# A fused tokenizer, attention and expert layer on one core: maxima and copies in turn, the value product by pairs, the third projection ahead of the last turning, ranks ahead of biases, and the gate first in the last pass

## The chip, the cores and the metric

The kernel runs on one core of a Trainium2 chip. The metric is device time in microseconds (us) of one execution; lower is better.

## What is computed

The input is 32 images of 3x96x96 and 32 texts of 77 tokens of width 256. The reference, cut to what matters here:

```python
h = layernorm(layernorm(patches(x)) @ W_proj + b_proj)      # 36 image tokens of width 256
h = concat([cls, h]) + pos_emb;  h = concat([h, txt])       # 114 tokens per image
q, k, v = split(layernorm2(h) @ w_qkv)                      # 16 heads of 64, rotary q and k
h = h + (softmax(q @ k.T / 8) @ v) @ w_out
f = layernorm(h)                                            # the expert layer reads this
s = softmax(f @ gate_w.T) + gate_b                          # 16 experts in 4 groups
# best 2 groups by the sum of their best two; best 2 experts in those
y = sum(weight_e * ((silu(f @ We1[e] + be1[e]) * (f @ We3[e] + be3[e])) @ We2[e] + be2[e]))
z = (silu(f @ ws1 + bs1) * (f @ ws3 + bs3)) @ ws2 + bs2
out = h + y + z
```

## The kernel before

Five engines each run a program of their own, written out by hand in the order of the code, and wait for one another on semaphores: TensorE (PE), VectorE (DVE), ScalarE (ACT), GpSimd (POOL), and SyncE (SP), which only issues transfers. The order of the work is that order of the code; nothing reorders it. First the patches become image tokens. Then eight passes (`body(g, prepare)` on every engine) take four images each, and every pass but the last (`prepare` true) also prepares the next group's normalisation, queries, keys and values. Last comes the expert stage: 72 tiles of rows from lists by expert, and a sum.

Results of PE lie in eight PSUM banks. `pe_bank_schedule` lists, in the order of use, which piece goes to which bank. PE may write a piece only when the bank's piece before it has been taken (`claim`), and readers wait until it is full (`await_full`). The order in that list and the order of the code must agree, so a piece that is moved changes what its bank waits for.

A pass, per image b of four, goes like this on PE: `scores(b)` into banks 0 to 3, one for every quarter r of the heads; on DVE `row_max`, on ACT `softmax_exp` (which frees the bank), on DVE `row_reciprocal`, on POOL `normalise`; on PE `turn_probs(b)`, which transposes the probabilities quarter by quarter into banks 5 and 4 in turn; `take_probs` copies each out of its bank (on DVE for images 0 to 2, on ACT for image 3); `attend(b)` on PE multiplies them with the values, 16 heads into banks 6 and 7; ACT and DVE split the result into two half precision parts (`take_oT`, `split_heads`); `project_heads(b)` on PE projects them into bank 4 ("wo"), and `add_attention(b)` on DVE adds that to the tokens and frees the bank.

PE's code starts an image's scores ahead of the turnings of the image before. For image 0, DVE does the four maxima of image 1 and then the four copies of image 0. `attend` waits for all four copies. For the last image PE ran `turn_probs(3)`, `project_heads(2)`, `attend(3)`; on DVE, `token_norm(0)` (the first two images' normalisation for the experts) stands ahead of `add_attention(2)`.

After the attention come the expert layer's parts for the group, on PE: `turn_rows` transposes the normalised tokens, two images at a time (p), into bank 5 ("fT"); `hidden(p)` is the shared experts' first layer; `gate_logits` the gate; `out_rows` twice adds the shared experts' second layer and, once the experts are chosen, the biases of the chosen experts (its left side "cT" is the weights, transposed on PE and copied by ACT). Seven `rank` matmuls and a sum then count every token's place in its expert's list. DVE makes the gate's choice in 33 small steps (`centre_logits`, `choose_groups`, `choose_experts`; between them ACT's `gate_exp`), then `add_out` and `list_rows`, after which POOL scatters the rows to the lists. In prepared passes eight `project_next` (queries and keys) and `next_values` of the next group stand between these on PE, and DVE and POOL rotate them (`turn_next`, `rotate`).

After the last pass SP and ACT write padding rows to the 16 lists (`pad_lists`, half each), once DVE has written the row of padding. The experts' first biases, `b13`, lie in the space of the rotated queries and keys; ACT loads them in the last pass, behind the last `silu` and ahead of `gate_exp`.

## Time and profile before

| | |
|---|---|
| time, median of 3 runs | 999.9 us (998.11 to 1003.41) |
| the profiled execution | 999.89 us, span 998.1 us |
| PE busy, 7394 matmuls | 826.4 us (83%) |
| DVE busy, 2068 instructions | 709.9 us (71%) |
| POOL busy | 454.1 us (45%) |
| ACT busy | 419.3 us (42%) |
| mean granted PE clock | 0.92 of full speed |

The page gives each engine's busy time, the clock that PE was granted in 40 slices, the chain of work that ended last, and the costliest groups of instructions. The eight passes begin (first scores) at 92.5, 177.6, 264.8, 353.5, 442.2, 530.9, 619.6 and 708.2 us; the experts' tiles run from 814 us. In the timeline, a line is a run of like instructions of one engine: its start, the time from its first start to its last end, the count behind the x, and in brackets the engine's idle time ahead of it with what released it. A matmul in full precision counts twice.

### The profile page before, as it was taken

To read this page: it belongs to the slowest core of one execution; us is meant where nothing else is said; L and a number is where in the kernel's file an instruction comes from. 1 tells how busy PE (TensorE), PEld (TensorE's weight loads), DVE (VectorE), ACT (ScalarE), POOL (GpSimd) and SP (SyncE) were. 2 spreads that over 40 slices of the span, in tenths; PEclk is the share of its full clock that TensorE was granted. 3 is DMA by queue.
4 is the path that set the end of the run, shared out by engine and by line. 5 is a ranking of instruction groups with operands and counts; after the bars stand their busy time and mean duration, and the time that the engine had idled before them with its cause. 6 is when DMAs were issued, how large, how long until landed. Compare 5 with 4: busy or idle time off the path is not lost.

```text
span 998.1 us, 22065 instructions
## 1 busy us (share of the span) xinstructions
PE 826.4 (83%) x7394; PEld 614.7 (62%) x7394; DVE 709.9 (71%) x2068; ACT 419.3 (42%) x1568; POOL 454.1 (45%) x451
## 2 busy tenths in 40 slices
PE   5679789889988988998898899889888339999940
PEld 3445776667577667766765776677577226666620
DVE  4767778687777867787787778677653627777746
ACT  4442842662374256327525631752553014334310
POOL 0327434752573365347436543743552124444430
PEclk9979999999989989998998999899989659999975
DMA  9423000100010010001001100100110454444489
GB/s 370 175 77 138 2 17 4 42 22 20 21 44 8 13 41 23 20 20 44 1 20 34 30 20 20 40 6 1 33 32 7 131 147 147 137 146 141 144 302 358
DMA packets 40125, 74.84 MB, mean 75 GB/s; under 512 B 8528, under 2 KB 28368, under 8 KB 39504
## 3 DMA queue, kind: packets, MB, share of 16 engines
q1 hardware_dynamic: 23384, 42.85, 12.9%
q0 software_dynamic: 9600, 17.93, 5.7%
q10 hardware_dynamic: 7032, 12.65, 3.9%
q8 instruction: 62, 1.02, 0.4%
q14 instruction: 47, 0.39, 0.1%
HBM read 44.48 MB, written 28.89 MB: 74 GB/s over the span
## 4 chain that ended last, share of the span: by engine, by line
PE 65%; DVE 15%; ACT 6%; issue 5%; DMA 4%; POOL 3%; SPq 2%; ACTq 0%; DVEq 0%; POOLq 0%
PE ps L1513 13%; PE ps L1586 9%; PE ps L1731 6%; PE ps L1551 5%; PE ps L1575 5%; PE ps L1524 5%; PE ps L1637 4%; ACT vp_space L824 4%; PE ps L1744 4%; PE ps L1609 4%; PE ps L1561 3%; DVE probT_space L1090 3%; POOL vp_space L687 2%; DVE smax L1077 2%; DMA rope_space<-expert_results 2%
## 5 line engine op out<-in xcount | busy, mean ns | idle before, releaser
L824 ACT ACTIVATE vp_space<-ps,smax 114x114 f32<-114x114 f32 x512 | 173.0, 391 | 74.8 <-DVE smax L1077 74.8
L687 POOL TENSOR_TENSOR vp_space<-vp_space,srec 114x456 f32<-114x456 f32 x128 | 123.7, 995 | 128.3 <-DVE srec L1084 128.1
L1513 PE MATMUL ps<-xT,w_parts 128*128 128x456 f16 x768 | 158.7, 360 | 5.7 <-DVE xT L1053 4.6
L677 POOL TENSOR_TENSOR qk_space<-qk_space,rope_space 128x456 f32<-128x456 f32 x64 | 73.6, 1150 | 168.3 <-DVE rope_space L1065 168.2
L824 ACT ACTIVATION_READ_ACCUMULATOR vp_space<-ps,smax 114x1 f32 x512 | 124.3, 243 | 0.0
L1513 PEld LDWEIGHTS ps<-xT,w_parts 128*128 128x128 f16 x768 | 74.1, 99 | 76.2 <-issue 10.0
L748 POOL DMA_INDIRECT expert_results<-qk_space,e_id x72 | 69.0, 959 | 91.3 <-DVE qk_space L1439 79.8
L1586 PE MATMUL ps<-w_parts,oT 128*114 128x256 f16 x768 | 91.5, 276 | 6.6 <-ACT probT_space L836 5.8
L695 POOL DMA_INDIRECT expert_lists<-rows,row_of x64 | 73.1, 1142 | 47.9 <-DVE tables L1245 26.3
L1077 DVE TENSOR_REDUCE smax<-ps 114x4 f32<-114x456 f32 x128 | 72.0, 624 | 31.9 <-PE ps L1551 31.9
L1561 PE MATMUL ps<-first,vp_space 114*114 114x114 f32 x512 | 71.3, 271 | 27.5 <-DVE probT_space L1090 20.1
L1586 PEld LDWEIGHTS ps<-w_parts,oT 128*114 128x114 f16 x768 | 84.5, 133 | 10.1 <-issue 7.3
L1524 PE MATMUL ps<-w_parts,xT 128*114 128x512 f16 x384 | 90.3, 393 | 0.0
L1575 PE MATMUL ps<-probT_space,vp_space 114*64 114x114 f32 x1024 | 68.6, 295 | 22.5 <-DVE probT_space L1090 22.5
L815 ACT ACTIVATE vp_space<-ps 114x512 f32<-114x512 f32 x64 | 36.3, 650 | 111.7 <-PE ps L1524 111.7
L1575 PEld LDWEIGHTS ps<-probT_space,vp_space 114*64 114x64 f32 x1024 | 61.2, 157 | 29.3 <-issue 15.4
L1561 PEld LDWEIGHTS ps<-first,vp_space 114*114 114x114 f32 x512 | 52.0, 137 | 43.7 <-issue 39.6
L1731 PE MATMUL ps<-w_space,qk_space 128*128 x288 | 77.2, 391 | 0.9 <-issue 0.4
L1551 PE MATMUL ps<-qk_space 32*114 32x114 f32 x2048 | 70.6, 294 | 4.3 <-ACT vp_space L824 4.2
L680 POOL TENSOR_TENSOR qk_space<-rope_space,qk_space 128x456 f32<-128x456 f32 x64 | 73.9, 1155 | 0.0
L1524 PEld LDWEIGHTS ps<-w_parts,xT 128*114 128x114 f16 x384 | 51.6, 137 | 35.0 <-issue 5.3
L1551 PEld LDWEIGHTS ps<-qk_space 32*114 32x114 f32 x2048 | 64.6, 203 | 11.8 <-issue 10.4
(196 smaller groups left out, 1459.8 us busy)
## 6 DMA issues: line engine op xcount, KB each, us to landing
vp_space<-expert_lists SPq DMA_DIRECT2D x72, 144.5 KB, 2.3
w_space<-in_w_all SPq DMA_DIRECT2D x8, 512.0 KB, 13.2
w_space<-in_w SPq DMA_DIRECT2D x1, 4096.0 KB, 12.4
qk_space<-expert_results SPq DMA_DIRECT2D x8, 456.0 KB, 7.1
rope_space<-expert_results SPq DMA_DIRECT2D x8, 456.0 KB, 9.9
qk_space<-in_patches SPq DMA_DIRECT2D x9, 384.0 KB, 13.1
h<-in_txt SPq DMA_DIRECT2D x8, 308.0 KB
sums_without_experts<-h ACTq DMA_DIRECT2D x8, 308.0 KB
```

The costliest lines, as they stand in the source:

```text
L677: rope_sum.by(nc.gpsimd.tensor_tensor(t[:, 0, :], t[:, 0, :], other[:, 0, :], ALU.subtract))
L680: rope_sum.by(nc.gpsimd.tensor_tensor(t[:, 1, :], other[:, 1, :], t[:, 1, :], ALU.add))
L687: s_norm.by(nc.gpsimd.tensor_tensor(p, p, srec[0:N, b % 2, r, :].unsqueeze(2).to_broadcast([N, 4, N]), ALU.mult))
L824: last = nc.scalar.activation(prob[0:N, b % 2, r, j, :], ps[0:N, bank, j * N:(j + 1) * N], ACT.Exp, bias=smax[0:N, b % 2, r, j:j + 1], acc ...
L1077: s_max.by(nc.vector.tensor_reduce(smax[0:N, b % 2, r, :], ps[0:N, bank, 0:4 * N].rearrange("p (j t) -> p j t", j=4), AX.X, ALU.max, negat ...
L1513: last = nc.tensor.matmul(ps[:, bank, 0:GT], wqk[:, wp, kc, which, half, j * 128:(j + 1) * 128], xT[:, xp, kc, :], start=(kc == 0 and (wp, ...
L1524: last = nc.tensor.matmul(ps[0:N, bank, :], xT[:, xp, kc, b * N:(b + 1) * N], wv[:, wp, kc, n * 512:(n + 1) * 512], start=(kc == 0 and (wp ...
L1551: last = nc.tensor.matmul(ps[0:N, r, j * N:(j + 1) * N], rotated[strip, 0, half, j, cols], rotated[strip, 1, half, j, cols], start=(half = ...
L1561: last = nc.tensor.transpose(ps[0:N, bank, j * N:(j + 1) * N], prob[0:N, b % 2, r, j, :], ident[0:N, 0:N])
L1575: last = nc.tensor.matmul(ps[DH * (i % 2):DH * (i % 2 + 1), bank, (i // 2) * N:(i // 2 + 1) * N], vv[0:N, b, head * DH:(head + 1) * DH], p ...
L1586: last = nc.tensor.matmul(ps[0:N, bank, 0:D], oT[:, xp, c, :], wout[:, wp, c, :], start=(c == 0 and (wp, xp) == SPLIT[0]), stop=(c == OC - ...
L1731: last = nc.tensor.matmul(ps[:, 2 + j, 0:2 * INTER], e_xT[:, j, kc, :], w13[:, bass.ds(e1, 1), kc, :].rearrange("p o n -> p (o n)"), start ...
```

## The change

Five edits, one of them only for the last pass:

- *Maxima and copies in turn.* For image 0, DVE takes one maximum of image 1 and one copy, four times, in place of four and four.
- *Value product by pairs of parts.* `attend` claims both banks at once and does the heads of quarters 0 and 1 when those two copies are there, then those of 2 and 3.
- *Third projection ahead of the last turning.* `project_heads(2)` stands ahead of `turn_probs(3)`, in the code and in the bank list.
- *Ranks ahead of the biases.* The rank matmuls stand ahead of the bias product, in the place where PE waited for ACT's copy.
- *Last pass, gate first.* `gate_logits` comes ahead of `hidden(1)`, whose banks become 2 and 3; ACT's `gate_exp` ahead of the second `silu` pair; DVE gates the hidden layer behind the choice and lists the rows ahead of the last addition; PE's ranks come ahead of both output products. SP loads the biases, once image 3's scores of the last pass are done.

```diff
@@ pe_bank_schedule @@
             if b + 1 < GB:
                 scores(g, b + 1)
-                projected(g, b - 1)
-                turned(g, b)
             else:
                 qk(g, 0)
-                turned(g, b)
-                projected(g, b - 1)
+            projected(g, b - 1)
+            turned(g, b)
             attended(g, b)
...
-            put(g, ("hid", 1, q), 6 + q)
+            put(g, ("hid", 1, q), 6 + q if g < GROUPS - 1 else 2 + q)
@@ sync, after the passes @@
+            for r in range(4):
+                await_full(sp, GROUPS - 1, ("s", GB - 1, r))
+            for half, name in enumerate(("L0_ffn_be1", "L0_ffn_be3")):
+                sp.dma_start(b13[:, :, half * INTER:(half + 1) * INTER], a[name].partition_broadcast(128)).then_inc(biases_in, 16)
             pad_lists(sp, 0)
@@ scalar @@
-                for q in range(SHC):
-                    silu(1, q)
-                if not prepare:
-                    for half, name in enumerate(("L0_ffn_be1", "L0_ffn_be3")):
-                        act.dma_start(b13[:, :, half * INTER:(half + 1) * INTER], a[name].partition_broadcast(128)).then_inc(biases_in, 16)
-
+                if prepare:
+                    for q in range(SHC):
+                        silu(1, q)
                 await_taken(act, g, ("gate",))
                 gate_exp.by(nc.scalar.activation(gate[0:N, 1, :, :], gate[0:N, 0, :, :], ACT.Exp, scale=1.0 / F_SCALE))
+                if not prepare:
+                    for q in range(SHC):
+                        silu(1, q)
@@ vector @@
-                row_max(1)
-                take_probs(0)
+                for r in range(4):
+                    row_max(1, (r,))
+                    take_probs(0, (r,))
...
-                gated(1, 0)
-                gated(1, 1)
+                if prepare:
+                    gated(1, 0)
+                    gated(1, 1)
                 centre_logits()
                 choose_groups()
                 turn_next(4)
                 choose_experts()
-                turn_next(5, 6, 7)
-                add_out()
-                list_rows()
+                if prepare:
+                    turn_next(5, 6, 7)
+                    add_out()
+                    list_rows()
+                else:
+                    gated(1, 0)
+                    gated(1, 1)
+                    list_rows()
+                    add_out()
@@ tensor: attend @@
-                    for r in range(4):
-                        await_taken(pe, g, ("pT", b, r))
-                    for c in range(2):
-                        bank = claim(g, ("o", b, c))
-                        for i in range(8):
-                            head = 8 * c + i
-                            j, r = divmod(head, 4)
...
-                        full[bank].by(last)
+                    banks = [claim(g, ("o", b, c)) for c in range(2)]
+                    for pair_of_rows in range(2):
+                        for r in (2 * pair_of_rows, 2 * pair_of_rows + 1):
+                            await_taken(pe, g, ("pT", b, r))
+                        for j in range(QUADS):
+                            for r in (2 * pair_of_rows, 2 * pair_of_rows + 1):
+                                head = 4 * j + r
+                                c, i = divmod(head, 8)
...
+                                if head % 8 == 7:
+                                    full[banks[c]].by(last)
@@ tensor: body @@
+                project_heads(2)
                 turn_probs(3)
-                project_heads(2)
                 attend(3)
...
-                hidden(1)
-                gate_logits()
+                if prepare:
+                    hidden(1)
+                    gate_logits()
+                else:
+                    gate_logits()
+                    hidden(1)
                 project_next(4)
+                if not prepare:
+                    rank_rows()
...
+                if prepare:
+                    rank_rows()
                 await_taken(pe, g, ("cT",))
                 out_rows([cT], [be2s[:, :]], False, True)
-                bank = claim(g, ("rank",))
...
```

`rank_rows` holds the rank matmuls that stood at the end, behind a wait for the choice.

How the order moves, at three places. The names ahead of an arrow are what is written. On DVE in a prepared pass, after image 1's scores (smax the maxima, probT the copies); before and now:

```order
L1077 TENSOR_REDUCE smax<-ps 114x4 [waits bank0_full]
L1077 TENSOR_REDUCE smax<-ps 114x4 [waits bank1_full]
L1077 TENSOR_REDUCE smax<-ps 114x4 [waits bank2_full]
L1077 TENSOR_REDUCE smax<-ps 114x4 [waits bank3_full]
L1090 COPY probT_space<-ps 114x456 [waits bank5_full]
L1090 COPY probT_space<-ps 114x456 [waits bank4_full]
L1090 COPY probT_space<-ps 114x456 [waits bank5_full]
L1090 COPY probT_space<-ps 114x456 [waits bank4_full]
```

```order
L1079 TENSOR_REDUCE smax<-ps 114x4 [waits bank0_full]
L1092 COPY probT_space<-ps 114x456 [waits bank5_full]
L1079 TENSOR_REDUCE smax<-ps 114x4 [waits bank1_full]
L1092 COPY probT_space<-ps 114x456 [waits bank4_full]
L1079 TENSOR_REDUCE smax<-ps 114x4 [waits bank2_full]
L1092 COPY probT_space<-ps 114x456 [waits bank5_full]
L1079 TENSOR_REDUCE smax<-ps 114x4 [waits bank3_full]
L1092 COPY probT_space<-ps 114x456 [waits bank4_full]
```

Each copy now stands behind its own maximum; the eight operations are the same.

On PE in a prepared pass, around the third projection (w_parts,oT is the projection, first,vp_space a quarter's turning, probT_space,vp_space the value product); before and now:

```order
L1561 MATMUL ps<-first,vp_space 114x114 [waits bank5_taken,s_norm]
L1561 MATMUL ps<-first,vp_space 114x114 x3
L1561 MATMUL ps<-first,vp_space 114x114 [waits bank4_taken,s_norm]
L1561 MATMUL ps<-first,vp_space 114x114 x3
L1586 MATMUL ps<-w_parts,oT 114x256 [waits bank4_taken,bank7_taken,bank6_taken]
L1586 MATMUL ps<-w_parts,oT 114x256 x23
L1575 MATMUL ps<-probT_space,vp_space 64x114 [waits bank5_taken,bank4_taken,bank6_taken]
L1575 MATMUL ps<-probT_space,vp_space 64x114 x7
L1575 MATMUL ps<-probT_space,vp_space 64x114 [waits bank7_taken]
L1575 MATMUL ps<-probT_space,vp_space 64x114 x7
```

```order
L1598 MATMUL ps<-w_parts,oT 114x256 [waits bank4_taken,bank7_taken,bank6_taken]
L1598 MATMUL ps<-w_parts,oT 114x256 x23
L1571 MATMUL ps<-first,vp_space 114x114 [waits bank5_taken,s_norm]
L1571 MATMUL ps<-first,vp_space 114x114 x3
L1571 MATMUL ps<-first,vp_space 114x114 [waits bank4_taken,s_norm]
L1571 MATMUL ps<-first,vp_space 114x114 x3
L1571 MATMUL ps<-first,vp_space 114x114 [waits bank5_taken,s_norm]
L1571 MATMUL ps<-first,vp_space 114x114 x3
L1571 MATMUL ps<-first,vp_space 114x114 [waits bank4_taken,s_norm]
L1571 MATMUL ps<-first,vp_space 114x114 x3
L1586 MATMUL ps<-probT_space,vp_space 64x114 [waits bank7_taken,bank5_taken,bank6_taken,bank4_taken]
L1586 MATMUL ps<-probT_space,vp_space 64x114 x7
```

The projection is ahead of the four turnings. Bank 4, which it fills, is now what the second turning waits for, and the product waits for its quarters in two places (bank 5 and 4 for each pair).

On PE at the end of the last pass (gw is the gate, vp_space,ws the hidden layer, chosen the ranks, ws,probT_space the output product, first,rows the weights' turning, tables,probT_space the bias product); before and now:

```order
L1620 MATMUL ps<-gw,vp_space 114x16 [waits bank4_taken]
L1620 MATMUL ps<-gw,vp_space 114x16 x23
L1637 MATMUL ps<-ws,probT_space 114x256 [waits bank5_taken,bank7_taken,bank6_taken]
L1637 MATMUL ps<-ws,probT_space 114x256 x3
L1637 MATMUL ps<-ws,probT_space 114x256 [waits bank6_taken]
L1637 MATMUL ps<-ws,probT_space 114x256 x3
L1685 MATMUL ps<-first,rows 17x114 [waits bank4_taken,gate_step]
L1685 MATMUL ps<-first,rows 17x114 x3
L1637 MATMUL ps<-tables,probT_space 114x256 [waits bank4_taken]
L1637 MATMUL ps<-tables,probT_space 114x256 x3
L1690 MATMUL ps<-chosen,before 114x64 [waits bank7_taken]
```

```order
L1633 MATMUL ps<-gw,vp_space 114x16 [waits bank4_taken,bank5_taken]
L1633 MATMUL ps<-gw,vp_space 114x16 x23
L1621 MATMUL ps<-vp_space,ws 128x228 [waits bank2_taken,bank5_taken]
L1621 MATMUL ps<-vp_space,ws 128x228 x11
L1621 MATMUL ps<-vp_space,ws 128x228 [waits bank3_taken]
L1621 MATMUL ps<-vp_space,ws 128x228 x11
L1659 MATMUL ps<-chosen,before 114x64 [waits bank7_taken,gate_step]
L1661 MATMUL ps<-chosen,ones 114x48
L1661 MATMUL ps<-chosen,ones 114x32
L1661 MATMUL ps<-chosen,ones 114x16
L1664 MATMUL ps<-chosen,ones 128x16 x4
L1650 MATMUL ps<-ws,probT_space 114x256 [waits bank5_taken,bank3_taken,bank2_taken]
```

The gate is ahead of the second hidden layer, the ranks wait for the choice themselves, and the output product comes behind them; the turning and the bias product follow it.

## Rows read from the trace of the kernel before

**Rows 1.** Waits of PE: what waited for whom, us in total, times, longest.

```profile
PE ps L1575 <- DVE probT_space L1090: 22.5, 24, 1.1
PE ps L1561 <- DVE probT_space L1090: 20.1, 24, 2.0
```

**Rows 2.** Windows from scores(1), passes 1, 2, 3, 8: PE, PEld, DVE, ACT, POOL busy, clock.

```profile
100.76:113.76 13.00, 10.05 (x200) 9.14 (x201) 10.60 (x32) 10.15 (x49) 6.75 (x8) 1.00 0.01 3
186.06:199.06 13.00, 9.89 (x184) 8.85 (x185) 9.13 (x30) 8.49 (x39) 10.87 (x12) 0.87 0.16 44
274.12:287.12 13.00, 10.06 (x177) 8.96 (x178) 8.44 (x28) 8.37 (x38) 10.87 (x12) 0.74 0.16 43
717.17:730.17 13.00, 10.07 (x176) 9.02 (x176) 6.31 (x15) 8.37 (x38) 8.30 (x9) 0.74 0.16 45
```

**Rows 3.** Timeline, start of pass 3: start, length, instruction, idle before it and releaser.

```profile
262.52 1.98 PE L1637 MATMUL ps<-tables,probT_space 17*114 17x256 f32 x8 [0.62 <-ACT probT_space L878]
...
264.84 2.89 PE L1551 MATMUL ps<-qk_space 32*114 32x114 f32 x64
...
267.81 2.25 DVE L1077 TENSOR_REDUCE smax<-ps 114x4 f32<-114x456 f32 x4 [0.86 <-PE ps L1551]
```

**Rows 4.** Timeline, pass 3, image 0: maxima, copies, value product, exponentials, next scores.

```profile
276.00 2.24 DVE L1077 TENSOR_REDUCE smax<-ps 114x4 f32<-114x456 f32 x4
...
278.16 1.16 DVE L1090 COPY probT_space<-ps 114x456 f32<-114x456 f32 x2
...
281.41 3.31 PE L1575 MATMUL ps<-probT_space,vp_space 114*64 114x114 f32 x32 [0.92 <-DVE probT_space L1090]
...
281.63 0.44 ACT L824 ACTIVATE vp_space<-ps,smax 114x114 f32<-114x114 f32 x1
...
284.65 2.48 PE L1551 MATMUL ps<-qk_space 32*114 32x114 f32 x64
```

**Rows 5.** Timeline, pass 3: normalisation after image 1, split of tokens after image 2.

```profile
293.64 1.38 DVE L1040 TENSOR_SCALAR xn<-h,ln_mv,ln_small 114x256 f32<-114x256 f32 x4
...
304.71 1.17 DVE L1053 TENSOR_TENSOR xT<-rope_space,xT 128x456 f16<-128x456 f32 x2
```

**Rows 6.** Timeline, pass 3: the last image's turning, the third projection, the value product.

```profile
309.72 1.02 PE L1561 MATMUL ps<-first,vp_space 114*114 114x114 f32 x8 [0.33 <-POOL vp_space L687]
...
310.50 2.33 DVE L1108 TENSOR_SCALAR rows<-h,ln_mv,ln_small 114x256 f32<-114x256 f32 x2 [0.69 <-POOL ln_small L668]
...
311.46 2.80 PE L1586 MATMUL ps<-w_parts,oT 128*114 128x256 f16 x24 [0.72 <-ACT probT_space L836]
311.49 1.19 POOL L680 TENSOR_TENSOR qk_space<-rope_space,qk_space 128x456 f32<-128x456 f32 x1
...
314.19 1.78 PE L1575 MATMUL ps<-probT_space,vp_space 114*64 114x114 f32 x32
314.30 0.42 DVE L1123 SCALAR_TENSOR_TENSOR h<-ps,h 114x256 f32<-114x256 f32 x1 [1.46 <-PE ps L1586]
```

**Rows 7.** Timeline, pass 8: second product, token normalisation, third projection.

```profile
736.64 3.31 PE L1575 MATMUL ps<-probT_space,vp_space 114*64 114x114 f32 x32 [0.93 <-DVE probT_space L1090]
...
753.19 0.74 DVE L1108 TENSOR_SCALAR rows<-h,ln_mv,ln_small 114x256 f32<-114x256 f32 x2 [2.11 <-POOL ln_small L668]
...
753.78 4.37 PE L1586 MATMUL ps<-w_parts,oT 128*114 128x256 f16 x24 [0.72 <-ACT probT_space L836]
```

**Rows 8.** Timeline, end of pass 8: output product, gate, bias product, padding row.

```profile
772.59 3.68 PE L1637 MATMUL ps<-ws,probT_space 128*114 128x256 f32 x16
...
775.45 0.26 ACT L874 ACTIVATE gate<-gate 114x64 f32<-114x64 f32 x1
...
783.84 0.94 PE L1685 MATMUL ps<-first,rows 114*17 114x114 f32 x4 [7.56 <-DVE rows L1230]
...
785.40 3.75 PE L1637 MATMUL ps<-tables,probT_space 17*114 17x256 f32 x8 [0.62 <-ACT probT_space L878]
...
791.72 0.29 DVE L1357 MEMSET vp_space<- 128x273 f32 x1
```

More of the change, by code:

```diff
@@ L1071, in own, with row_max @@
                     dve.wait_ge(s.sem, s.at(g, n))
-                def row_max(b):
-                    for r in range(4):
+                def row_max(b, banks=range(4)):
+                    for r in banks:
                         bank = await_full(dve, g, ("s", b, r))
@@ L1613, in gate_logits @@
                 def gate_logits():
+                    await_taken(pe, g, ("fT", 1))
                     bank = claim(g, ("gate",))
@@ L1640, in out_rows, with rank_rows @@
                             full[bank].by(last)
+                def rank_rows():
+                    pe.wait_ge(gate_step.sem, gate_step.at(g, CHOSEN_STEP + 1))
+                    bank = claim(g, ("rank",))
+                    nc.tensor.matmul(ps[0:N, bank, 0:GB * E], before[:, :], chosen[0:N, :, :].rearrange("p b e -> p (b e)"), start=True, stop=False)
+                    for b in range(1, GB):
+                        last = nc.tensor.matmul(ps[0:N, bank, b * E:GB * E], ones[0:N, 0:N],
+                                                chosen[0:N, 0:GB - b, :].rearrange("p b e -> p (b e)"), start=False, stop=(b == GB - 1))
+                    for b in range(GB):
+                        last = nc.tensor.matmul(ps[:, bank, GB * E:(GB + 1) * E], ones[0:N, :], chosen[0:N, b, :],
+                                                start=(b == 0), stop=(b == GB - 1))
+                    full[bank].by(last)
                 def next_values():
@@ L1686, in body @@
                 full[bank].by(last)
+                if prepare:
+                    rank_rows()
                 await_taken(pe, g, ("cT",))
                 out_rows([cT], [be2s[:, :]], False, True)
-                bank = claim(g, ("rank",))
-                nc.tensor.matmul(ps[0:N, bank, 0:GB * E], before[:, :], chosen[0:N, :, :].rearrange("p b e -> p (b e)"), start=True, stop=False)
-                for b in range(1, GB):
-                    last = nc.tensor.matmul(ps[0:N, bank, b * E:GB * E], ones[0:N, 0:N],
-                                            chosen[0:N, 0:GB - b, :].rearrange("p b e -> p (b e)"), start=False, stop=(b == GB - 1))
-                for b in range(GB):
-                    last = nc.tensor.matmul(ps[:, bank, GB * E:(GB + 1) * E], ones[0:N, :], chosen[0:N, b, :],
-                                            start=(b == 0), stop=(b == GB - 1))
-                full[bank].by(last)
             passes(body)
```

11 lines of the change are left out of this document (5 added, 6 removed).

## The prediction

> **What bounds the kernel now.** I read the page, then the waits of TensorE, then its granted clock over equal stretches of each pass, then the timelines of pass 3 and of the end. TensorE (PE) is busy for most of a pass; its longest waits are for VectorE's (DVE's) copies of the turned probabilities, ahead of a value product and ahead of a turning, 24 times each [rows 1]. The stretch from the second image's scores on shows a second cost: the granted clock is 1.00 (2.4 GHz) in pass 1, 0.87 in pass 2 and 0.74 in passes 3 to 8 (six alike, two shown), so part of it runs at 1.2 GHz [rows 2]; ahead of it PE waited 2 us and then 0.9 us around image 0's copies. Behind the last image's attention PE runs through to the end of a pass. So a pass is an exchange between PE, DVE and ScalarE (ACT) up to the third projection, and PE alone after it; the last pass, with nothing of a next group to project, waits far more. My sum is made against the profiled execution, 999.89 us for a span of 998.1; the median of the runs is 999.9, so nothing is added.
>
> **Ranks ahead of the biases.** PE waits 0.62 us for ACT's copy before the bias product [rows 3]; eight small matmuls (about 0.4 us) now fill that, and the next pass's scores begin 0.4 us sooner. What that is worth: in pass 3 the scores ran partly at half clock, and DVE stood idle 0.86 us before the first maximum [rows 3], which is the ceiling. If the clock falls at the same moment as now, all of the 0.8 comes; if it falls at the same work, 0.4. I take 0.6 for passes 3 to 7. In passes 1 and 2 the scores ran at full clock, DVE's listing ended last, and it is nothing. Nothing is queued behind the added work but the bias product, whose copy takes longer than it.
>
> **Maxima and copies in turn, value product by pairs (image 0).** DVE does the same eight operations, 0.56 us each maximum and 0.58 each copy [rows 4]. From 276.00 they end at 280.56 if no turning is late; the third and fourth turnings can start after the first and second copy (277.1 and 278.3), so they are in time. Before, the last copy ended at 281.15. PE's first half of the product now runs from about 279.0, between the copies, and the second half from 280.8: it ends at 281.7 at full clock or 282.4 at half, where it ended at 284.65 [rows 4]. The next scores need ACT's exponentials, whose last began at 281.63 and lasted 0.44 [rows 4]; the delayed maxima don't hold them (its last four, of under 0.45 each, begin after 280.3; the fourth maximum now ends by 280.0). So the scores of image 2 start at 282.3 instead of 284.65. From there it depends on the clock: at full clock they take 1.8 and end at 284.1, a gain of about 2.5 after the rest of that image; at half they end near 286, a gain of 1.05. Pass 1 ran all at full clock [rows 2]: by the same rows its product would have ended at 283.1 (281.41 and 1.7), so there is at most 0.8 to gain before the exponentials hold, and less by what half clock had delayed the turnings here. The waits of 2.0 and 0.9 become pieces of at most 1.0, less than what went before the fall, but not gone. I take 1.8 for passes 3 to 7, 1.0 for pass 2 (its clock lost half as much), 0.5 for pass 1.
>
> **Pairs in images 1 and 2.** The product saves half of itself, 0.85 us, but in a pass that prepares the next group DVE must then end the normalisation (four operations from 293.64) before PE turns the tokens, and the split of the turned tokens (to 305.88) before PE projects them [rows 5]; both ended within 0.3 us of the product. Nothing is gained: DVE is late next. In pass 8 neither stands there and both halves count in part.
>
> **Third projection ahead of the last turning.** This I price as a loss in passes 1 to 7. Before, the last turning went part by part behind GpSimd (POOL), with waits of 0.33 and 0.72, then the projection, then the product from 314.19 to 315.9 [rows 6]. Now the projection (2.73 us, 311.46 to 314.19) starts where the turning did, at 308.4 (309.72 less its wait and a microsecond for the two parts ahead), and ends at 311.1, hiding POOL. The first part is turned by 311.6. The second needs bank 4, which the projection now fills: it is free only when DVE has added that projection. DVE's queue has the token normalisation ahead of the addition, 310.50 to 312.83 in spite of being two short operations [rows 6]. So the addition (0.42) ends at 313.25; parts two and three turn 313.5 to 314.4; part four waits for the copy of part two (0.6) until 314.7 and turns by 315.2; the pairs run 315.2 to 317.0. That is 1.0 later than 315.9, in each of seven passes, and PE runs through after it, so it stays.
> The two normalisations take 2.33 us while POOL rotates, until 312.68, and 0.74 in pass 8 where POOL is idle [rows 6, 7]. At 0.74 the addition would follow the projection at once and the product would end 0.8 earlier than now. The row of the same pass is the nearest, and the change moves neither of the two against the other, so the sum uses +1.0. The Trainium skill, "SBUF — State Buffer", section "Who interferes with whom", says that a DVE tensor_scalar in a two-port mode and a GpSimd instruction block one another for a whole instruction, whoever starts first; the trace agrees, 1.17 us for one against 0.37. By that rule the sum is +1.0, without it -0.8.
> PE stands idle 2 us here (311.6 to 313.5) and 0.3 more before part four, much like the waits of 2.0 and 0.9 before the falls at image 0 [rows 2, 4]. So I add for the clock: none at best, 1.7 us at worst (half of a stretch like the half-clock one that lengthened the product from 1.7 to 3.3, [rows 4]); I take 0.85. Together +1.85, bounds +1.0 and +2.7.
>
> **Last pass, up to its gate.** Ranks of pass 7 bring 0.4. Image 0 brings 1.05 to 2.5 as above, the pairs 0.85 more, and at best the second product's half clock (3.31 for 1.7, [rows 7]) another 1.6: 1.9 to 4.95, I take 3.4. The third projection gains here: it waited for ACT at 753.78 and then ran at half clock, 4.37 us [rows 7]. Now it starts when image 2's heads are split, near 750.4, and ends at 753.2; the normalisation takes 0.74 and the addition ends at 754.4, so the product ends at 758.0 instead of 759.8: 1.85.
>
> **Its gate first.** Now the gate's exponential comes at 775.45, behind the second hidden layer on PE and behind two loads of biases in ACT's queue [rows 8]. Gate first, it comes at about 770.95, 4.5 us sooner, so the choice that ended at 783.8 ends at 779.3. But the hidden layer's output product (3.68 us at full clock at 772.59), done before under the choice, now waits for DVE's two gating operations behind the choice, until 780.25. PE has then been idle 6 us; after a like wait the bias product ran at half clock (3.75 against 1.98, [rows 3, 8]). The output product takes 5.4 (if the clock rises midway) to 7.2 us, the turning and copy 1.1, the bias product 2.0 to 3.75, the last addition 0.8: it ends at 789.8 to 793.1. Behind it DVE writes the padding row that SyncE's padding waits for, now at 791.72 [rows 8]; listing the rows no longer stands between. Between 1.9 earlier and 1.4 later; I take 1.0 earlier, as PE's dense work should lift the clock. The lists' scatter starts some 10 us sooner, but the padding is what ends last, so that is priced at nothing. The two bias loads move to SyncE, idle there, over 40 us ahead of use: nothing.
>
> **The sum.** Passes 3 to 7: -0.6 - 1.8 + 1.85 = -0.55 each, -2.75. Pass 2: -1.0 + 1.85 = +0.85. Pass 1: -0.5 + 1.85 = +1.35. Pass 8: -0.4 - 3.4 - 1.85 = -5.65. End: -1.0. In all -7.2: 999.9 - 7.2 = **992.7 us**.
>
> **Rivals.** *It cancels.* The clock still falls at image 0, so each lower bound holds: passes 3 to 7 -0.6 - 1.05 + 1.85 = +0.2 each, pass 2 -0.5 + 1.85 = +1.35, pass 1 +1.35, pass 8 -0.4 - 1.9 - 1.85 = -4.15, end 0: 999.4. For it: the waits there are shortened, not removed. Against it: image 0 has the most idle time that goes.
> *The last turning eats the rest (slower).* Bank 4, held until DVE's addition, costs +2.7 in all seven passes, 18.9, with half clock after it, and image 0 returns only pass 1's 0.5, the ranks nothing: 18.9 - 3.5 - 4.15 = +11.25, 1011.2. It is slower by 5 us once image 0 and ranks together return under (18.9 - 4.15 - 5)/7 = 1.4 a pass. For it: the 2.33 is the same in every prepared pass. Against it: image 0's product is tied to copies that surely end sooner.
> *The clock holds everywhere.* Image 0 gives 2.5, ranks 0.8, the last turning costs +1.0: passes 3 to 7 -2.3 each, pass 2 -1.25 + 1.0 = -0.25, pass 1 -0.8 + 1.0 = +0.2, pass 8 -0.4 - 4.95 - 1.85 = -7.2, end -1.9: -20.65, 979.2.
> That the change doesn't do what it says is shut out for the order of the work, not for the end, where the gate's 4.5 us are nearly all given back.
>
> **How the numbers follow.** My forecast (985 to 995) has 0.48, cancelling 0.28, slower 0.10, the clock holding 0.14. A measurement can tell about 0.5%, 5 us, from no change. Faster by more than that is 0.48 + 0.14 = 0.62; same 0.28; slower 0.10. The range 980 to 1004 leaves out the slower rival and about half of the last, 0.17 in all.
>
> **What would show it.** Right: in prepared passes PE's wait for DVE's addition in the last turning, some 2 us, and the product about 1 us later behind the projection; image 0's product in two halves, the clock of that stretch above 0.74; in pass 8 the projection at full clock; at the end the choice 4.5 us sooner behind the second turning, and the padding row only 1 us. Wrong: no such wait at bank 4 (then near 980), or 0.74 still at image 0 and half clock after the last turning (then 1000 or more).

## The result and the profile after

The changed kernel takes 985.08 us (median of four runs, 983.24 to 987.56) against 999.9: ratio 0.9849, interval 0.9813 to 0.9885. The forecast was 992.7. Sign and range hold, but the change brought 14.8 us where 7.2 were forecast. Medians are of all runs; a ratio leaves out runs that lie over 1.5% above the fastest of their kernel, so the two can differ by some us. The profiled execution has a span of 984.2 for 998.1, and its first scores begin at 94.06 for 92.48: those 1.6 us lie ahead of the first changed instruction.

The length of each pass in us, from its first scores to the next pass's (pass 8: to the end of the span), by the timelines of the profiled executions. The last three columns belong to experiments below:

| pass | before | change | pairs alone | turns and pairs | third projection back |
|---|---|---|---|---|---|
| 1 | 85.1 | 84.6 | 85.3 | 85.0 | 83.7 |
| 2 | 87.2 | 88.4 | 87.3 | 86.4 | 84.9 |
| 3 | 88.7 | 86.5 | 86.3 | 85.1 | 85.0 |
| 4 | 88.7 | 87.2 | 86.2 | 85.0 | 85.0 |
| 5 | 88.7 | 86.1 | 85.1 | 85.0 | 85.0 |
| 6 | 88.7 | 88.2 | 85.0 | 85.0 | 85.0 |
| 7 | 88.6 | 86.3 | 85.5 | 85.3 | 86.3 |
| 8 and end | 289.8 | 283.0 | 287.7 | 287.3 | 281.0 |

The windows of the changed kernel from each pass's second scores (passes 1, 2, 3, 8), the columns as in [rows 2]:

```profile
102.33:115.33 13.00, 10.70 (x204) 9.55 (x204) 10.52 (x33) 10.46 (x52) 6.75 (x8) 1.00 0.01 3
188.04:201.04 13.00, 11.50 (x197) 10.13 (x198) 10.60 (x32) 9.86 (x48) 10.86 (x12) 0.87 0.16 44
276.90:289.90 13.00, 10.69 (x204) 9.55 (x204) 10.58 (x33) 10.45 (x52) 10.86 (x12) 1.00 0.16 43
710.59:723.59 13.00, 11.31 (x195) 9.95 (x196) 8.20 (x19) 9.57 (x46) 8.31 (x9) 0.87 0.16 45
```

The clock of pass 3 is 1.00 where it was 0.74; pass 8 has 0.87. By the same window it is 1.00 in passes 1, 3, 5 and 7 and 0.87 in 2, 4, 6 and 8. A clock of 0.74 over 13 us is 6.8 us at 1.2 GHz, one of 0.87 is 3.4. Image 0 of pass 3 in the changed kernel's timeline, where [rows 3, 4] stood:

```profile
267.44 3.04 PE L1561 MATMUL ps<-qk_space 32*114 32x114 f32 x58
...
276.90 1.87 PE L1561 MATMUL ps<-qk_space 32*114 32x114 f32 x64 [0.77 <-ACT vp_space L826]
...
280.12 0.57 PE L1571 MATMUL ps<-first,vp_space 114*114 114x114 f32 x4 [0.42 <-DVE probT_space L1092]
281.20 0.57 PE L1571 MATMUL ps<-first,vp_space 114*114 114x114 f32 x4 [0.50 <-DVE probT_space L1092]
281.71 1.01 PE L1586 MATMUL ps<-probT_space,vp_space 114*64 114x114 f32 x16
283.36 1.00 PE L1586 MATMUL ps<-probT_space,vp_space 114*64 114x114 f32 x16 [0.65 <-DVE probT_space L1092]
285.09 1.87 PE L1561 MATMUL ps<-qk_space 32*114 32x114 f32 x64 [0.73 <-ACT vp_space L826]
```

The product runs in two halves of 1.0 each where it took 3.31. PE's waits around the copies are 0.42, 0.50 and 0.65, and the third scores wait 0.73 for ACT's exponentials, so these are what is late next. The last turning of pass 3, where [rows 6] stood:

```profile
308.54 2.78 PE L1598 MATMUL ps<-w_parts,oT 128*114 128x256 f16 x24
...
310.44 2.33 DVE L1110 TENSOR_SCALAR rows<-h,ln_mv,ln_small 114x256 f32<-114x256 f32 x2 [0.53 <-POOL ln_small L670]
...
311.43 1.19 POOL L682 TENSOR_TENSOR qk_space<-rope_space,qk_space 128x456 f32<-128x456 f32 x1
...
312.69 0.41 DVE L1125 SCALAR_TENSOR_TENSOR h<-ps,h 114x256 f32<-114x256 f32 x1
...
313.24 0.96 PE L1571 MATMUL ps<-first,vp_space 114*114 114x114 f32 x8 [1.53 <-DVE h L1125]
...
314.54 0.58 PE L1571 MATMUL ps<-first,vp_space 114*114 114x114 f32 x4 [0.33 <-ACT probT_space L838]
...
315.04 1.79 PE L1586 MATMUL ps<-probT_space,vp_space 114*64 114x114 f32 x32
```

The order of events is that of the prediction: the projection ends at 311.3, the second part waits 1.53 us for bank 4, and DVE's addition stands behind a normalisation of 2.33 us beside POOL. The product ends at 316.8 for 316.0, but the pass did not begin at the same moment. From the third product's end to the fourth's, which is what the edit can change, it is 11.8 us for 10.0 (10.85 in the kernel with pairs alone below, whose third product ends 0.9 sooner). Of PE's waits this one is the longest in total:

```profile
PE ps L1571 <- DVE h L1125: 16.3, 24, 1.7
```

The half clock that I added behind it came in two passes of seven. The windows of the changed kernel from the end of the third product to that of the fourth, passes 2 and 3:

```profile
217.01:230.37 13.36, 10.35 (x85) 8.39 (x86) 7.43 (x17) 3.27 (x7) 6.63 (x7) 0.87 0.00 1
305.07:316.83 11.76, 8.74 (x85) 6.99 (x86) 7.43 (x16) 3.02 (x7) 6.63 (x7) 1.00 0.01 3
```

The last pass and the end, where [rows 7, 8] stood:

```profile
739.36 2.80 PE L1598 MATMUL ps<-w_parts,oT 128*114 128x256 f16 x24 [1.55 <-DVE oT L1118]
...
756.18 1.43 PE L1633 MATMUL ps<-gw,vp_space 128*114 128x16 f16 x24 [1.29 <-DVE vp_space L1132]
...
758.17 0.26 ACT L873 ACTIVATE gate<-gate 114x64 f32<-114x64 f32 x1 [1.40 <-DVE gate L1182]
...
766.55 0.30 PE L1659 MATMUL ps<-chosen,before 114*114 114x64 f16 x1 [6.58 <-DVE rows L1232]
...
767.45 6.36 PE L1650 MATMUL ps<-ws,probT_space 128*114 128x256 f32 x16 [0.24 <-issue]
...
774.82 1.98 PE L1650 MATMUL ps<-tables,probT_space 17*114 17x256 f32 x8 [0.62 <-ACT probT_space L880]
...
777.59 0.29 DVE L1367 MEMSET vp_space<- 128x273 f32 x1
```

The third projection now runs at full clock (2.80 for 4.37), and the gate's exponential comes 11.3 us behind the fourth product's end (746.9) for 15.6. The output product, now behind the choice, takes 6.36 for 3.68, most of it at half clock. The padding row is written 30.7 us behind that end, for 31.9.

### The profile page after: what moved, and what is told of

Its sections match the earlier page's. It is cut to its first block, busy times and chain, and to the rows that moved or that the text cites. A ratio compares the mean times of both kernels' runs of the same rounds, so it can differ in the third digit from the quotient of the medians.

```text
span 984.2 us, 22116 instructions
## 1 busy us (share of the span) xinstructions
PE 813.4 (83%) x7394; PEld 605.1 (61%) x7394; DVE 706.3 (72%) x2068; ACT 416.9 (42%) x1568; POOL 453.8 (46%) x451
## 4 chain that ended last, share of the span: by engine, by line
PE 60%; DVE 15%; ACT 10%; issue 5%; DMA 4%; POOL 3%; SPq 2%; ACTq 0%; DVEq 0%; POOLq 0%
PE ps L1523 14%; ACT vp_space L826 8%; PE ps L1598 7%; PE ps L1756 6%; PE ps L1561 5%; PE ps L1650 5%; PE ps L1534 4%; PE ps L1769 4%; PE ps L1621 3%; PE ps L1571 3%; POOL vp_space L689 2%; DVE probT_space L1092 2%; DMA rope_space<-expert_results 2%; PE ps L1749 2%; PE ps L1586 2%
## 5 line engine op out<-in xcount | busy, mean ns | idle before, releaser
L1571 PE MATMUL ps<-first,vp_space 114*114 114x114 f32 x512 | 73.6, 274 | 28.9 <-DVE h L1125 16.3
L1079 DVE TENSOR_REDUCE smax<-ps 114x4 f32<-114x456 f32 x128 | 74.0, 625 | 24.4 <-PE ps L1561 24.3
L1534 PE MATMUL ps<-w_parts,xT 128*114 128x512 f16 x384 | 87.4, 385 | 0.0
L1561 PE MATMUL ps<-qk_space 32*114 32x114 f32 x2048 | 68.4, 282 | 15.1 <-ACT vp_space L826 15.1
L1561 PEld LDWEIGHTS ps<-qk_space 32*114 32x114 f32 x2048 | 62.2, 190 | 22.0 <-issue 20.5
L1586 PE MATMUL ps<-probT_space,vp_space 114*64 114x114 f32 x1024 | 63.7, 274 | 5.2 <-DVE probT_space L1092 5.2
L1092 DVE COPY probT_space<-ps 114x456 f32<-114x456 f32 x96 | 59.4, 628 | 7.8 <-PE ps L1571 7.8
```

Source lines behind the costliest of these rows:

```text
L1079: s_max.by(nc.vector.tensor_reduce(smax[0:N, b % 2, r, :], ps[0:N, bank, 0:4 * N].rearrange("p (j t) -> p j t", j=4), AX.X, ALU.max, negat ...
L1092: taken[bank].by(nc.vector.tensor_copy(probT[0:N, r, :], ps[0:N, bank, 0:4 * N]))
L1534: last = nc.tensor.matmul(ps[0:N, bank, :], xT[:, xp, kc, b * N:(b + 1) * N], wv[:, wp, kc, n * 512:(n + 1) * 512], start=(kc == 0 and (wp ...
L1561: last = nc.tensor.matmul(ps[0:N, r, j * N:(j + 1) * N], rotated[strip, 0, half, j, cols], rotated[strip, 1, half, j, cols], start=(half = ...
L1571: last = nc.tensor.transpose(ps[0:N, bank, j * N:(j + 1) * N], prob[0:N, b % 2, r, j, :], ident[0:N, 0:N])
L1586: last = nc.tensor.matmul(ps[DH * (i % 2):DH * (i % 2 + 1), banks[c], (i // 2) * N:(i // 2 + 1) * N], vv[0:N, b, head * DH:(head + 1) * DH ...
```

## The experiments

Each is timed in three or five rounds against the kernel before, whose medians in the four groups of runs lie between 1000.5 and 1002.5. Lengths within a pass are read from the timelines.

**Pairs alone**, on the kernel before: only the value product's loop is that of the change.

```
-  for c in range(2): for i in range(8): head = 8 * c + i
+  for pair_of_rows in range(2): for j in range(QUADS): for r in its two rows: head = 4 * j + r
```

> The kernel before with only the value product by pairs of parts (all images); maxima and copies stay in their old order. Theory: PE's wait of 2.0 us for the first copy stays, so the half clock behind it stays too (0.74 in the 13 us from the second scores, passes 3 to 8); the product's first half now fills PE's wait for the fourth copy, and the third scores start 1.2 to 1.7 us sooner in passes 3 to 7, nothing at images 1 and 2 of prepared passes, 2 to 3 us in pass 8: 8 to 11 us, 989 to 992. Rival 1: the pairs alone make the half clock go (0.9 or more in that stretch): 2.5 a pass, 982 to 985. Rival 2: the second half ends no sooner than the whole product did: under 2 us, 998 to 1000.

Measured: 985.0 us, ratio 0.9875 (0.9809 to 0.9942). My theory fell, the first rival holds. The timeline of this kernel in pass 5, image 0, and its windows from the second scores of passes 2 and 5:

```profile
451.78 1.11 PE L1561 MATMUL ps<-first,vp_space 114*114 114x114 f32 x8 [2.02 <-DVE probT_space L1090]
452.82 1.89 PE L1576 MATMUL ps<-probT_space,vp_space 114*64 114x114 f32 x32
455.17 1.87 PE L1551 MATMUL ps<-qk_space 32*114 32x114 f32 x64 [0.45 <-ACT vp_space L824]
```

```profile
188.57:201.57 13.00, 10.98 (x196) 9.98 (x196) 10.29 (x32) 9.66 (x46) 10.86 (x12) 0.87 0.16 44
446.96:459.96 13.00, 10.52 (x204) 9.54 (x204) 10.62 (x33) 10.46 (x52) 10.87 (x12) 1.00 0.16 43
```

In the kernel before, image 0 looks like this in pass 1 (two lines) and in pass 3 (one line, with the product in [rows 4]):

```profile
105.57 1.11 PE L1561 MATMUL ps<-first,vp_space 114*114 114x114 f32 x8 [2.02 <-DVE probT_space L1090]
107.61 1.78 PE L1575 MATMUL ps<-probT_space,vp_space 114*64 114x114 f32 x32 [0.93 <-DVE probT_space L1090]
...
278.93 1.56 PE L1561 MATMUL ps<-first,vp_space 114*114 114x114 f32 x8 [2.02 <-DVE probT_space L1090]
```

With pairs alone the wait of 2.02 us for the first copy is still there, to the hundredth, and in passes 3 to 7 what follows it runs at full clock: turning 1.11 for 1.56, product 1.89 for 3.31 [rows 4]. From the second to the third scores it is 8.21 us in these passes, for 10.5; passes 2 and 8 have 0.87. And pass 1 of the kernel before has both waits, 2.02 and 0.93, at a clock of 1.00. So neither the one wait nor both by themselves bring the half clock. From the fourth scores to the end of the fourth product it is 19.87 us in both kernels, and from the third to the fourth scores of pass 1, at full clock in both, 10.74 for 10.84: images 1 and 2 give nothing in a prepared pass, as forecast.

**Turns alone**, on the kernel before.

```
-  row_max(1)
-  take_probs(0)
+  for r in range(4):
+      row_max(1, (r,))
+      take_probs(0, (r,))
```

> The kernel before with only the second image's maxima and the first image's copies in turn on DVE; the value product still waits for all four copies, and nothing else is changed. Theory: the half clock from 279 to 286 in pass 3 follows PE's wait of 2.0 us for the first copy; in turn that wait becomes 0.4, so the clock of the 13 us from the second scores rises from 0.74 to about 1.00 in passes 3 to 8, and the step from the second to the third scores falls from 10.5 to about 8.6 as in pass 1: 1.9 in five passes, 1.0 in pass 2, 1.6 in pass 8, so 11 to 12 us, 988 to 989. Rival: the clock falls whatever the shape of the waits; then only the copies' 0.6 us and the earlier turning come back, 0.6 in each of eight passes: 995.

Measured: 994.47, ratio 0.9974 (0.9939 to 1.0009). The time is the rival's, but neither theory holds in full. PE's waits at image 0 are 0.43, 0.50 and 1.7 in passes 5 and 6 alike, but the clock is not, in the windows of this kernel from their second scores:

```profile
452.82:465.82 13.00, 10.38 (x188) 9.31 (x189) 9.57 (x31) 8.93 (x41) 10.86 (x12) 0.87 0.16 43
540.75:553.75 13.00, 10.37 (x203) 9.43 (x204) 10.50 (x32) 10.36 (x51) 10.87 (x12) 1.00 0.16 43
```

**Turns and pairs**, on the kernel before.

> The kernel before with maxima and copies in turn and the value product by pairs, and nothing else. Theory: the pairs are what keeps the clock up at image 0; with them the step from the second to the third scores is 8.2 at full clock, bound by ACT's exponentials, with or without the turns (8.19 in the changed kernel, 8.21 with pairs alone). So the turns add nothing: 983 to 987, as with pairs alone (985.0). Rival: the turns' shorter waits let the clock hold at the first scores as well, in all passes: 85.0 us a pass and 975 to 980.

Measured: 977.98, ratio 0.9763 (0.9728 to 0.9799): the rival. The windows from the second scores of passes 2 and 8:

```profile
188.23:201.23 13.00, 10.69 (x205) 9.56 (x204) 10.52 (x33) 10.39 (x52) 10.86 (x12) 1.00 0.16 44
700.13:713.13 13.00, 10.69 (x205) 9.56 (x204) 8.42 (x19) 10.29 (x52) 8.47 (x9) 1.00 0.16 45
```

With both, the clock is 1.00 at image 0 in every pass, and in passes 3 to 7 also at the first scores; such a pass takes 85.0 us (pass 7 85.3) for 88.7. These two edits alone beat the whole change by 7 us.

**Third projection back** behind the last turning in the prepared passes of the changed kernel; the last pass keeps it ahead.

```
-  project_heads(2); turn_probs(3)
+  if prepare: turn_probs(3); project_heads(2)
+  else: project_heads(2); turn_probs(3)
```

(and the bank schedule likewise)

> The changed kernel with the third projection back behind the last turning in the seven prepared passes (the last pass keeps it ahead). Theory: in those passes the move is a loss, because the turning's second part waits for the bank that the projection fills and DVE empties it late. Then the stretch from the third product's end to the fourth's goes from 11.7 us (13.3 in passes 2 and 6) back to 9.96 and the third product's end stays where it is; less the 0.9 that the pairs of image 2 give to a wait for the tokens' split, each prepared pass gains 0.9, passes 2 and 6 some 2.4: 9.5 us in all, 975.6. Rival 1: the wait for POOL and ACT that comes back is worth as much as the wait for DVE, 0 to 2 us in all, 983 to 985. Rival 2: the half clock that stood behind the last turning in passes 2 and 6 shows up in another stretch, 4.5 to 6.5 us in all, 979 to 981.

Measured: 972.33, ratio 0.9753 (0.9697 to 0.981): 12.8 us faster than the change, where the theory had 9.5. From the third product's end to the fourth's it is 10.85 in all seven passes, for 11.8 (13.3 in passes 2 and 6): 6.4 us of waits and 3.1 of half clock. Another 3.4 go between a pass's first and third scores: there passes 3 to 8 of the changed kernel each have 3.4 us of half clock, and here passes 3 to 6 and 8 have none. So the moved projection is a loss, and part of its price is paid in the pass behind.

**Addition first**: in the changed kernel DVE adds the third projection ahead of the first token normalisation.

```
-  token_norm(0); add_attention(2); token_stats(2)
+  add_attention(2); token_stats(2); token_norm(0)
```

> The changed kernel with DVE's third addition and its statistics ahead of the first token normalisation (all passes). Theory: the bank is held by the 2.33 us of the normalisation in DVE's queue, not by the projection. Then the second part is turned at about 311.7 instead of 313.24 in pass 3, the fourth product ends some 1.5 us sooner in each prepared pass, and the half clock of passes 2 and 6 there (3.1 us in all) goes too: 10.5 to 13.6 us, 971.5 to 974.5. Rival 1: the addition itself waits or is slowed by POOL's rotations as the normalisation is, so that at most 0.5 a pass comes back: 980 to 982. Rival 2: ACT's copies of the turned parts are next and hold the product: 0.8 a pass, 977 to 980.

Measured: 970.36, ratio 0.9736 (0.968 to 0.9792): 14.7 us faster than the change, a little more than the theory's 10.5 to 13.6. The last turning of pass 4 in its timeline:

```profile
385.49 2.78 PE L1598 MATMUL ps<-w_parts,oT 128*114 128x256 f16 x24
...
388.38 0.42 DVE L1125 SCALAR_TENSOR_TENSOR h<-ps,h 114x256 f32<-114x256 f32 x1 [1.52 <-PE ps L1598]
388.53 1.14 POOL L682 TENSOR_TENSOR qk_space<-rope_space,qk_space 128x456 f32<-128x456 f32 x1
...
388.95 1.01 PE L1571 MATMUL ps<-first,vp_space 114*114 114x114 f32 x8 [0.29 <-DVE h L1125]
389.18 0.97 DVE L1110 TENSOR_SCALAR rows<-h,ln_mv,ln_small 114x256 f32<-114x256 f32 x2
...
390.75 1.79 PE L1586 MATMUL ps<-probT_space,vp_space 114*64 114x114 f32 x32
```

Projection, addition and second part follow one another at once (PE's wait 0.29 for 1.53), and the stretch is 10.37 us in all seven passes. So the queue behind the normalisation was the price, not the projection's place. The two normalisations now take 0.97 beside one of POOL's rotating operations, 2.33 beside two and 0.74 beside none [rows 6, 7].

**Ranks back** behind the bias product, in the changed kernel, and in the one with the third projection back.

```
-  if prepare: rank_rows()
   out_rows([cT], [be2s[:, :]], False, True)
+  if prepare: rank_rows()
```

> The changed kernel with the ranks back behind the bias product in the prepared passes. Theory: the second scores wait for ACT's exponentials and these for DVE's listing, which needs both the bias product and the ranks; so the first scores start 0.9 us later and the second scores at the same moment, 11.94 us from the last turned weights' start to the second scores either way, and the time stays within 1.5 us: 984 to 986.5. Rival: half clock at the first scores makes their start count, 0.45 us in each of seven passes as the sum had it: 988 to 989.

> The changed kernel with both the third projection and the ranks of the prepared passes back where they were. Theory: the ranks' own place is worth nothing where the clock holds (11.94 us from the first scores' release to the second scores either way); the 6.6 us that they were worth beside the moved third projection were half clock behind the last turning in four passes instead of two. So this is the time with the third projection back alone: 971 to 974. Rival: the ranks are worth 6 us anywhere: 978 to 979.

Measured: 991.72 (0.9901, 0.9865 to 0.9937) for the first, slower than both its theory and its rival; 973.69 (0.9749, 0.97 to 0.9798) for the second, as its theory had it. Beside the moved projection the ranks look worth 6.6 us, with intervals that overlap a little; without it 1.4, which lies within them. From the start of the weights' turning to the second scores it is 11.94 us with the ranks ahead (2.57 and 9.37) and behind (3.49 and 8.45) wherever the clock held. In the first of the two kernels four passes have half clock behind the last turning, two in the changed kernel; that stretch is 3.3 us longer in all, half of the 6.6. Read the other way, the moved projection costs 12.8 us with the ranks ahead and 18.0 (991.7 less 973.7) with the ranks behind: what one part is worth depends on the others.

**End as before**, in the changed kernel: gate behind the second hidden layer, output product under the choice, lists last, bias loads on ACT.

```
-  gate_logits(); hidden(1); rank_rows()
+  hidden(1); gate_logits()
-  choose_experts(); gated(1, 0); gated(1, 1); list_rows(); add_out()
+  gated(1, 0); gated(1, 1); ... choose_experts(); add_out(); list_rows()
```

> The changed kernel with the end of the last pass as before: its gate behind the second hidden layer, its output product under the choice, ranks and lists last, the bias loads on ACT. Theory: the 4.5 us of the earlier gate were given back because the output product moved behind the choice and ran at half clock (6.4 us for 3.7); undone, the end is 1.0 us longer: 986, 985 to 987. Rival 1: the earlier lists and bias loads were worth more than that, 3 to 5 us: 988 to 990. Rival 2: the product under the choice is worth more than the gate: 982 to 984.

Measured: 987.3, ratio 0.9856 (0.9819 to 0.9894), 2.2 slower than the change, between theory and first rival and within the intervals. Its profiled execution has half clock behind the last turning in four passes, ahead of anything that this edit touches.

**Listing split**, on the kernel with the addition first: DVE reads the ranks at the pass's end and does the rest of the listing behind the next first maxima.

```
   row_max(0)
+  late.pop()()
...
-  list_rows()
+  take_ranks(); late.append(list_rows)
```

> The changed kernel with the third addition ahead of the token normalisation (970.4 alone) and the listing split: DVE takes the ranks and moves the next row on at the pass's end as now, and does the other five listing operations (1.35 us) behind the next pass's first maxima. Theory: the listing holds these maxima, and through the exponentials the second scores (PE waits 1.87 us there); the step from the first to the second scores falls from 9.37 to about 8.3, where the value projection ends, in passes 2 to 8: 7.5 us, 963. Rival 1: the listing in its new place holds the reciprocals and POOL's normalisation, and the turned parts come later by as much: 969 to 971. Rival 2: the shorter step moves a stretch of half clock into each pass: 966 to 969.

Measured: 963.98, ratio 0.9627 (0.9592 to 0.9661). That is 6.4 us of the theory's 7.5. The step from the first to the second scores is 8.62 for 9.37 in four of passes 2 to 8 and 9.0 to 9.4 in the others, 3.8 less in all. Another 3.5 is half clock behind the second scores, which three passes of the kernel with the addition first had (9.3 to 9.6 to the third scores for 8.2) and none here; the end gives 0.6 back.

**Gating amid the choice**, on that kernel: in the last pass the two gating operations stand within the choice of groups, and the ranks follow the output product.

```
   step(nc.vector.tensor_tensor(S[4], S[1], S[2], ALU.add))
+  if not prepare:
+      gated(1, 0); gated(1, 1)
```

> The kernel with the addition first and the listing split (964.0), and in the last pass DVE's two gating operations amid the choice, as soon as ACT's second half is there, so that PE's output product runs under the choice again, with the ranks behind it; the gate stays first. Theory: the output product's 6.4 us at half clock stand between the choice and the last addition; under the choice they go, less 0.8 us by which the gating delays the choice, so the padding row is written 4 to 5 us sooner: 959 to 960. Rival 1: the expert lists' scatter, which starts 1 us later, ends last instead: 964 to 965. Rival 2: the bias product and turning run at half clock after a longer wait: 962.

Measured: 961.75, ratio 0.9615 (0.9568 to 0.9661), the fastest here, though not clear of the last by its interval. Its output product, and its padding row:

```profile
742.50 3.68 PE L1660 MATMUL ps<-ws,probT_space 128*114 128x256 f32 x16 [1.08 <-DVE probT_space L1141]
...
752.96 0.29 DVE L1377 MEMSET vp_space<- 128x273 f32 x1
```

The product runs under the choice at full clock (3.68 for 6.64 in the kernel that it is made from), and from the first scores of pass 8 to the padding row it is 69.7 us for 75.0. Of these 5.3 us, 3.1 reach the end of the span (277.1 for 280.3 from the same scores). The theory's 959 to 960 was not reached: passes 2 and 3 of this execution have half clock at their first scores that the kernel it is made from had not, 2.1 us in all.

**Both kernels again**, unchanged, for a second profile.

> The kernel before once more, unchanged, for its profile. What is open is why the same wait of 2.0 us for the first copy was followed by half clock in the kernel before and not with pairs alone. Theory 1: the shape of the waits decides; then image 0 of passes 3 to 8 shows half clock for 6.8 us again in each pass, the pass takes 88.7 us again, span 997 to 999. Theory 2: it also depends on the moment at which the wait comes; then passes of the same code differ in this execution from the first one, by 1 us or more in some passes, and the span lies elsewhere between 988 and 1004.

> The changed kernel once more, unchanged, for its profile. Theory 1, the shape of the waits decides: half clock behind the last turning in passes 2 and 6 again and in no other, span 984. Theory 2, the moment decides too: half clock behind the last turning in other passes than 2 and 6, or in more or fewer of them, 1.5 us each, span 981 to 990.

Measured: 999.39 and 984.79; the spans of the profiled executions are 998.2 and 980.0, the second of them 1.0 below the range of theory 2 and 4.0 below theory 1. Theory 2 holds for the passes: in the kernel before, passes 1 to 3 take 86.7, 86.7 and 87.1 for 85.1, 87.2 and 88.7, and from pass 4 on 88.7 again. The windows from the second scores of passes 3 and 4 in this execution:

```profile
274.65:287.65 13.00, 10.05 (x185) 9.01 (x186) 9.34 (x30) 8.65 (x40) 10.88 (x12) 0.87 0.16 44
362.58:375.58 13.00, 10.05 (x177) 9.00 (x178) 8.44 (x28) 8.38 (x38) 10.87 (x12) 0.74 0.15 42
```

In the changed kernel the half clock behind the last turning stands in pass 5 alone. From the third product's end to the fourth's, passes 2 and 5:

```profile
216.23:228.01 11.78, 8.75 (x86) 6.98 (x86) 7.44 (x16) 3.03 (x7) 6.64 (x7) 1.00 0.01 1
476.23:489.59 13.36, 10.35 (x86) 8.37 (x86) 7.51 (x17) 3.28 (x7) 6.62 (x7) 0.87 0.00 1
```

## Why the prediction was wrong

**The step that failed is image 0**: "at full clock ... a gain of about 2.5", "at half ... 1.05", of which I took 1.8 for passes 3 to 7, in all 0.5 + 1.0 + 9.0 + 3.4 = 13.9 us with pass 8. The two edits alone bring 22.5 (1000.5 less 978.0; 23.7 by their ratio). What I had halved went whole: the 10.2 us at 1.2 GHz that each of passes 3 to 7 had before (6.8 at image 0, 3.4 at the first scores) became none, and such a pass gained some 3.6 us. Two thirds of that are the step from second to third scores (10.5 to 8.2), and 0.6 the scores of image 2 at full clock: together 2.9, where my bound at full clock was 2.5. The other 0.7 is the first scores' half clock, which I had put down to the ranks. The reason that I gave, a fall behind PE's waits of 2.0 and 0.9 us, fails too: with pairs alone the wait of 2.0 stays and the clock holds in passes 3 to 7, and pass 1 of the kernel before, whose clock of 1.00 stands in [rows 2], has both waits.

**Third projection, prepared passes**: 7 x 1.85 = 12.95 forecast, 12.8 measured by putting it back. The mechanism (bank 4, the queue behind the normalisation) is shown by the rows and by the addition put first. The split was off: the wait costs 0.9 for my 1.0, and the 0.85 a pass for the clock came as 1.6 in two passes and otherwise in the pass behind. That the sum comes within 0.2 is luck in part: half clock behind the last turning came in two passes here, in one in the second execution, and in four with the ranks back.

**Images 1 and 2**: nothing in prepared passes, as forecast. **Ranks**: 3.4 forecast; 1.4 without the moved projection, and nothing where the clock holds, since DVE's listing needs the bias product anyway. I had said so for passes 1 and 2 alone.

**Last pass**: from its first scores to the fourth product's end 45.7 for 51.6, 5.9 sooner where 5.65 were summed (the ranks' 0.4 among them). **End**: from there to the last instruction 237.3 for 238.2, 0.9 sooner where 1.0 was forecast, and by the forecast exchange: the gate 4.3 sooner, the output product behind the choice mostly at half clock, though I had expected the clock to rise under it. How good that 0.9 is stays open: in the second executions the same stretch is 235.6 for 240.8. (By its own terms the sooner bound of my sum there is 789.6 and not 789.8.)

So with the medians of the runs in place of the estimates, one part after another: pairs 15.5 and turns 7.0 sooner, the last pass's own edits 4.3 (978.0 to 973.7), ranks 1.4, the moved projection 12.8 later. That these add up, to 15.4, proves nothing, since each step starts where the last one ended. The split is known to some 4 us: by the ratios, each against the kernel before in its own group, the steps are 12.5, 11.2, 1.4, nothing and 9.6 later. By the medians the other three terms were right within 2 us each and their errors cancel to 0.4; image 0 with its pairs, 8.6 too little, is the miss by either reckoning. Of the rivals, "the clock holds everywhere" had the mechanism of the two edits alone, but the whole change keeps 3.4 us of half clock or more in every pass from the second on; "the last turning eats the rest" named the part that costs, at 2.7 a pass where 1.8 was measured.

What stays open is what decides at a given wait whether the clock falls. The same kernel shows it in other passes in a second execution, and the same waits are followed by 1.00 in one pass and 0.87 in the next. That pairs and turns together end it in passes 3 to 7 is measured, in that kernel and in the one with the third projection and the ranks back; why these two do, and why the changed kernel, which has both, keeps some, is not shown.

## What to carry to other kernels

Where every pass shows the same stretch at half clock, price an edit to it twice, with the stretch kept and with all of it gone, its echo in the next pass included, and do not take the middle of the two. Before a wait is given as the reason for a half clock, look for a pass that has the same wait at full clock: here the first pass had it. When a step is moved ahead of another, look for the buffer that it fills and for the instruction that empties it: that instruction's place in its own queue was worth more here (14.7 us) than anything that the move hid. And a change of several parts is worth taking apart: one part of this one cost nearly as much as the whole gained.

## What was not expected of the hardware

The granted clock of one piece of code is not fixed: in two executions of the kernel before, pass 3 had 0.74 and 0.87 from its second scores on, and its runs, some sixty, lie between 988.6 and 1005.4 us, while the six of the kernel with the addition first, with less half clock, lie within 4 us. And a pair of DVE normalisations that takes 0.74 us alone took 0.97 beside one of POOL's rotating operations and 2.33 beside two.
